# Cross-attention and expert kernel: values and sums of exponentials in one product, normalisations on GpSimd, steps reordered

## The chip, the cores and the metric

One core of one Trainium2 chip. The metric is the device time of one execution in microseconds. The kernel before took 198.07 us (median of three runs, 198.07 to 198.66). Its profiled execution took 197.83 us, of which 196.0 us are the span from the first to the last instruction.

## The reference, cut to what matters

For each of 16 batches of 256 tokens with 128 features there is a cross-attention onto 64 context rows, and then one feed-forward expert chosen per batch.

```python
x = x + xattn(layernorm(x), ctx, ctx)
x = x + ffn(layernorm(x))

def xattn(Q_input, K_input, V_input):           # 16 heads of 8 features
    Q, K, V = Q_input @ Wq.T + bq, K_input @ Wk.T + bk, V_input @ Wv.T + bv
    weights = softmax(Q K^T / sqrt(8))          # 256 tokens x 64 keys for each head
    return concat_heads(weights @ V) @ Wo.T + bo

def ffn(x):                                     # top-1 of 8 experts, for a whole batch
    top1 = argmax(mean_tokens(x) @ Wr + br)
    return relu(x @ W1[top1] + b1[top1]) @ W2[top1] + b2[top1]
```

## The kernel before

The work is a pipeline over 16 batches. Each engine has a queue written out by hand: a loop over steps t (`STEPS`, -3 to 19), and in each step pieces of work for several batches, guarded by `live(n)`. Semaphores join the queues; each engine runs its own strictly in order.

For batch n the attention starts in step n-3 (statistics of x on VectorE, L775 and L797). In step n-2, GpSimd forms 1/sqrt(var + eps) by a power (`rsqrt`, L298 and L301) and a shift (L317, L321), ScalarE normalises x (`normalise1`, L424), TensorE transposes it (L643), and ScalarE copies it out (L432). In step n-1 follows the query product (`project_q`, L496). ScalarE stores a high part of the query (`high_q`, L394), VectorE a low part (`low_q`, L696), and SP rearranges both by DMA into `q_stack` (`stack_q`, L242 and L245). In step n TensorE computes scores for the row maximum against `k_all` (`scores_for_max`, L511) in two halves that share two PSUM banks, VectorE reduces them (L704), TensorE transposes the maxima (L611), ScalarE copies them, and SP puts them into `q_stack` (L257). `k_all` holds eight masked copies of the keys, made by VectorE (`place_k`, L678), 256 columns each for the first four batches and 768 for the rest, in steps -2, 0 and 1. `k_diag` is built on GpSimd (`diag_k`, L307).

In step n+1 the transposed scores, with the maximum subtracted, come from `k_diag` and `q_stack` (`scores_t`, L533), and ScalarE takes the exponential (`exp_group`, L399), four instructions of 128x512. Rows are keys, so the softmax sum lies across partitions. `heads_product` (L564) is called twice, with tiles of 32 output columns of the array, accumulating over two groups: first with a constant mask of ones (`v_mask`), which gives the sums in `ps_q`, then with the masked values `v_diag`, which gives the numerators in `ps_pv`. `v_diag` is made for each batch on GpSimd (`diag_v`, L335). VectorE takes the reciprocal of the sums (L751) and multiplies (L768). The output projection (L655) and the residual with its bias (`add_bo` L327, L786) end the attention.

In step n+2 VectorE normalises the residual (L717, L731) with GpSimd's `rsqrt`, TensorE transposes it (L605), the routing logits follow (L628), VectorE picks the expert (L759, L779, L790) and SP loads its 578 KB (`load_expert`, L268). In step n+3 come the up product (`up`, L544) and the relu (L438), in step n+4 the down product (`down`, L553), the last sum (L744) and the store (L251).

On TensorE a step runs in this order: first half of the maximum products, first half of the transposed scores, query product, down product of an older batch, second halves, sums, transposes, values, logits, up product, transposes, up product, output projection. All eight PSUM banks have fixed roles (`ps_max`, `ps_pv`, `ps_q`, `ps_o`, `ps_ring`).

## Time and profile before

| | us |
|---|---|
| median of three runs | 198.07 |
| profiled execution | 197.83 |
| its span | 196.0 |
| TensorE busy | 163.3 |
| VectorE busy | 137.4 |
| ScalarE busy | 99.7 |
| GpSimd busy | 77.2 |

Busy times are sums over the span. A busy TensorE is not TensorE at its peak, since matmuls overlap and their ends are modelled. The granted clock is the share of full speed that TensorE was given in a stretch. A 32-bit float product appears as two matmul records. "Idle before" is the time for which an engine stood still ahead of an instruction, with what ended it.

### The profile page before, as it was taken

Reading aid. Unit: us, or ns where it says so; the run is one execution under the profiler, and the core shown is the slowest. Engines: PE = TensorE matmul, PEld = TensorE weight load, DVE = VectorE, ACT = ScalarE, POOL = GpSimd, SP = SyncE. Lnnn points to the kernel's source line nnn. Section 1 sums busy time; section 2 is a strip of 40 time slices with the busy share of each in tenths; the row PEclk is TensorE's granted clock in tenths of the full one; section 3 lists DMA queues with packets and bytes.
Section 4 is the critical chain, followed back from the end, with each engine's and each line's share of the span. In section 5 each row is a group of like instructions: output and inputs, shape, how many; then the busy total and the mean of one; then the engine's idle time right before and its main releaser. Section 6 shows DMA issues by size and latency. Waiting matters only on the chain.

```text
span 196.0 us, 4263 instructions
## 1 busy us (share of the span) xinstructions
PE 163.3 (83%) x1350; PEld 113.6 (58%) x1350; DVE 137.4 (70%) x392; ACT 99.7 (51%) x245; POOL 77.2 (39%) x157
## 2 busy tenths in 40 slices
PE   0449559387898989898989898989898989898894
PEld 0226532234385858585858484848484848575673
DVE  5185985988758686868686868686868685946400
ACT  3333244345564747474747474747474735363241
POOL 7408093094608080707070707070707141431120
PEclk9999975969699999999999999999999999999999
DMA  6993142020506160606060606060516060412540
GB/s 184 363 331 107 72 172 87 2 80 21 187 7 201 34 202 33 206 28 208 26 212 21 217 19 221 14 224 7 177 57 228 12 228 8 149 44 105 141 157 27
DMA packets 19510, 23.62 MB, mean 121 GB/s; under 512 B 1824, under 2 KB 14880, under 8 KB 19488
## 3 DMA queue, kind: packets, MB, share of 16 engines
q1 hardware_dynamic: 17648, 22.06, 34.1%
q10 hardware_dynamic: 1840, 1.29, 2.2%
q8 instruction: 11, 0.18, 0.4%
q14 instruction: 11, 0.09, 0.1%
HBM read 13.12 MB, written 2.10 MB: 78 GB/s over the span
## 4 chain that ended last, share of the span: by engine, by line
PE 73%; DVE 8%; ACT 8%; issue 5%; DMA 3%; POOL 1%; SPq 0%; DVEq 0%; ACTq 0%; POOLq 0%
PE ps_ring L544 14%; PE ps_pv L553 14%; PE ps_pv L564 9%; PE ps_max L511 7%; ACT probs_t L399 6%; PE ps_q L564 6%; PE ps_ring L533 4%; PE ps_q L496 4%; PE ps_o L655 4%; PE ps_o L605 3%; DVE k_all L678 3%; PE ps_max L611 2%; DVE negmax L704 2%; PE ps_q L643 2%; DMA x_sb<-in_x 2%
## 5 line engine op out<-in xcount | busy, mean ns | idle before, releaser
L399 ACT ACTIVATE probs_t<-ps_ring 128x512 f32<-128x512 f32 x64 | 36.1, 594 | 31.0 <-PE ps_ring L533 30.9
L704 DVE TENSOR_REDUCE negmax<-ps_max 128x8 f32<-128x512 f32 x64 | 41.5, 672 | 2.2 <-PE ps_max L511 2.2
L298 POOL TENSOR_TENSOR ve<-mv,eps_sb 128x2 f32<-128x2 f32 x32 | 6.5, 202 | 85.1 <-DVE mv L717 76.8
L751 DVE RECIPROCAL inv_sum<-ps_q 128x256 f32<-128x256 f32 x16 | 28.1, 1758 | 9.1 <-PE ps_q L564 9.1
L544 PE MATMUL ps_ring<-xn_t,ew 128*128 128x256 f32 x128 | 33.8, 391 | 0.2 <-DMA ew<-in_experts 0.2
L553 PE MATMUL ps_pv<-ew,hid_t 128*128 128x128 f32 x256 | 31.8, 277 | 0.5 <-ACT hid_t L438 0.5
L553 PEld LDWEIGHTS ps_pv<-ew,hid_t 128*128 128x128 f32 x256 | 30.8, 192 | 2.3 <-DMA ew<-in_experts 0.6
L438 ACT ACTIVATE hid_t<-ps_ring,ew 128x256 f32<-128x256 f32 x64 | 25.5, 479 | 9.6 <-PE ps_ring L544 9.6
L564 PE MATMUL ps_q<-probs_t,cst 128*32 128x256 f32 x256 | 22.6, 428 | 8.8 <-ACT probs_t L399 8.8
L544 PEld LDWEIGHTS ps_ring<-xn_t,ew 128*128 128x128 f32 x128 | 22.1, 190 | 2.7 <-issue 0.3
L301 POOL TENSOR_TENSOR rstd<-ve,minus_half 128x2 f32<-128x2 f32 x32 | 22.5, 704 | 2.5
L511 PE MATMUL ps_max<-k_all,q_parts 64*128 64x512 f32 x64 | 16.6, 515 | 6.7 <-DVE negmax L704 6.7
L786 DVE TENSOR_TENSOR x<-ps_o,x_bo 128x256 f32<-128x256 f32 x16 | 6.8, 424 | 21.7 <-PE ps_o L655 21.7
L346 POOL TENSOR_TENSOR x_b<-x,ew 128x256 f32<-128x256 f32 x16 | 11.6, 726 | 18.7 <-DMA ew<-in_experts 13.2
L564 PE MATMUL ps_pv<-probs_t,v_diag 128*32 128x256 f32 x256 | 18.8, 415 | 0.0
L564 PEld LDWEIGHTS ps_q<-probs_t,cst 128*32 128x32 f32 x256 | 5.2, 111 | 19.6 <-ACT probs_t L399 17.3
L643 PE MATMUL ps_q<-cst,xn 128*128 128x128 f32 x32 | 6.8, 298 | 11.4 <-ACT xn L424 7.6
L408 ACT ACTIVATE xn_t<-ps_o 128x256 f32<-128x256 f32 x16 | 6.1, 383 | 19.6 <-PE ps_o L605 19.6
L432 ACT COPY xn_t<-ps_q 128x256 f32<-128x256 f32 x16 | 6.0, 372 | 18.7 <-PE ps_q L643 18.7
L424 ACT ACTIVATE xn<-x_sb,shift,rstd 128x128 f32<-128x128 f32 x32 | 14.0, 483 | 2.8 <-POOL shift L321 2.8
L731 DVE TENSOR_SCALAR xn<-x,mv,rstd 128x128 f32<-128x128 f32 x32 | 10.6, 373 | 4.3 <-POOL rstd L301 2.7
L533 PE MATMUL ps_ring<-q_stack,k_diag 64*128 64x256 f32 x128 | 13.2, 285 | 0.0
(58 smaller groups left out, 227.7 us busy)
## 6 DMA issues: line engine op xcount, KB each, us to landing
q_stack<-q_parts SPq DMA_DIRECT2D x48, 128.0 KB, 2.1
ew<-in_experts SPq DMA_DIRECT2D x16, 320.0 KB, 3.2
ew<-in_experts SPq DMA_DIRECT2D x16, 258.0 KB, 2.7
out_y<-y_sb SPq DMA_DIRECT2D x16, 128.0 KB, 2.0
x_sb<-in_x SPq DMA_DIRECT2D x2, 768.0 KB, 9.6
k_stack<-k_parts SPq DMA_DIRECT2D x3, 384.0 KB, 3.1
ctx_sb<-in_ctx_t ACTq DMA_DIRECT2D x1, 768.0 KB, 10.9
x_sb<-in_x SPq DMA_DIRECT2D x1, 384.0 KB, 5.9
```

The lines of the kernel that those rows point to most:

```text
L301: nc.gpsimd.tensor_tensor(rstd[:, par], ve[:, par], minus_half[:].unsqueeze(2), ALU.pow).then_inc(rstd_done, 1)
L346: nc.gpsimd.tensor_tensor(x1_b2[:], x1[:, par], b2_of(par).unsqueeze(1).to_broadcast([P, QT, D]), ALU.add).then_inc(x1b2_done, 1)
L399: nc.scalar.activation(probs_t[:, 2 * g:2 * g + 2, :], SCORE_BANK[g][:], ACT.Exp, scale=SCALE).then_inc(exp_done, 1)
L424: nc.scalar.activation(xn1[:, par, q, :], x_sb[:, n, q, :], ACT.Identity, scale=rstd1[:, par, q, :], bias=shift1[:, par, q, :]).then_inc(x ...
L438: nc.scalar.activation(hid_t[:, c, :], UP_BANK[half][:, c % 2, :], ACT.Relu, bias=b1_of(par, c)).then_inc(hid_done, 1)
L511: nc.tensor.matmul(ps_max[i][:], q_parts[rows, par, 0, q * P:(q + 1) * P], k_all[rows, :, n * KEYS:(n + 1) * KEYS], start=True, stop=True) ...
L533: mm = nc.tensor.matmul(SCORE_BANK[2 * part + i][:, low, :], k_diag[rows, slot, n].rearrange("p h k -> p (h k)"), q_stack[rows, par, slot, ...
L544: mm = nc.tensor.matmul(UP_BANK[half][:, c % 2, :], ew[:, par, c * P:(c + 1) * P], xn2_t[:, par, :], start=True, stop=True)
L553: mm = nc.tensor.matmul(ps_pv[:, 0, q * P:(q + 1) * P], hid_t[:, c, q * P:(q + 1) * P], w2_of(par, c), start=(c == 0 and q == 0), stop=(c ...
L564: mm = nc.tensor.matmul(bank[32 * tile:32 * (tile + 1), part, :], weights(a, c), probs_t[:, c, :], start=(a == 0), stop=(a == 1), tile_pos ...
L704: nc.vector.tensor_reduce(negmax[:, par, q, i * 8:(i + 1) * 8], ps_max[i][:].rearrange("p (h k) -> p h k", k=KEYS), AX_X, ALU.max, negate= ...
L751: nc.vector.reciprocal(inv_sum[:], ps_q[:, 0, :]).then_inc(inv_done, 1)
```

## The change

- The values carry a second column beside each value column that is one for the keys of the same half: `v_all` is built once for all batches, by VectorE in two scalar-tensor-tensor instructions per four batches (`v_of`) and by one GpSimd copy for the ones (`one_columns`). One `heads_product` of eight matmuls without accumulation gives numerators and sums in alternating rows of `bank_g`.
- ScalarE copies that bank to `heads_sb` (`copy_heads`), and SP splits it with two DMAs of 128 KB, odd rows to `denom`, even rows to `numer` (`split_heads`). VectorE inverts `denom` (`invert_sums`), GpSimd multiplies (`normalise_heads`).
- Both layer normalisations are applied on GpSimd (`norm1`, `norm2`: subtract and multiply, two 128x128 tensor-scalar instructions each). ScalarE's `normalise1`, VectorE's normalisation and GpSimd's shift go.
- The maximum products use four banks and run in one go, as do the transposed scores. All banks get other roles.
- Attention of batch n ends in step n+3 (output projection, residual, second normalisation), routing is in step n+4, the expert in step n+5, the last sum in step n+6; `STEPS` ends at B + 6. On every engine the order within a step is new.
- Only four key copies of the first four batches stay on VectorE; the others go to GpSimd, in groups of 4, 6 and 6 batches, in steps -1, 1, 4 and 5, and `diag_k` in steps 0, 2, 3, 6 and 7. Two of the four loads of x are issued later.

The core of the diff:

```diff
+            def norm1(n):
+                par = n % 2
+                rsqrt(n, mv1, ve1, rstd1, st1_done, ve1_done, rstd1_done)
+                if n >= 2:
+                    pool.wait_ge(tr1_done, n - 1)
+                for q in range(QT):
+                    nc.gpsimd.tensor_scalar(xn1[:, par, q, :], x_sb[:, n, q, :], mv1[:, par, q, 0:1],
+                                            rstd1[:, par, q, :], ALU.subtract, ALU.mult).then_inc(xn1_done, 1)
...
+            def normalise_heads(n):
+                pool.wait_ge(inv_done, n + 1)
+                pool.wait_ge(numer_in, 16 * (n + 1))
+                if n >= 1:
+                    pool.wait_ge(o_proj, n)
+                nc.gpsimd.tensor_tensor(attn_t[:], numer[:], inv_sum[:], ALU.mult).then_inc(attn_done, 1)
...
             for t in STEPS:
+                if live(t - 3):
+                    add_bo(t - 3)
+                    normalise_heads(t - 3)
+                if live(t - 5):
+                    add_b2(t - 5)
                 if live(t + 2):
                     norm1(t + 2)
...
+                if t == 1:
+                    place_k(1, range(8))
+                if t == 2:
                     diag_k(1, 0)
+                if live(t - 3):
+                    norm2(t - 3)
+                if t == 3:
+                    diag_k(1, 1)
+                if t == 4:
+                    place_k(2, range(4))
+                if t == 5:
+                    place_k(2, range(4, 8))
...
+            def split_heads(n):
+                sp.wait_ge(heads_out, n + 1)
+                if n >= 1:
+                    sp.wait_ge(inv_done, n)
+                sp.dma_start(denom[:], heads_sb[1::2]).then_inc(denom_in, 16)
+                if n >= 1:
+                    sp.wait_ge(attn_done, n)
+                sp.dma_start(numer[:], heads_sb[0::2]).then_inc(numer_in, 16)
...
             for t in STEPS:
+                if live(t - 6):
+                    store_y(t - 6)
+                if live(t - 2):
+                    split_heads(t - 2)
+                if live(t - 4):
+                    load_expert(t - 4)
+                if live(t):
+                    stack_max(t)
                 if live(t + 1):
                     stack_q(t + 1)
...
+            def copy_heads(n):
+                act.wait_ge(pv_done, n + 1)
+                if n >= 1:
+                    act.wait_ge(numer_in, 16 * n)
+                    act.wait_ge(denom_in, 16 * n)
+                nc.scalar.copy(heads_sb[:], bank_g[:]).then_inc(heads_out, 1)
...
             for t in STEPS:
+                if live(t - 2):
+                    copy_heads(t - 2)
                 if live(t - 1):
                     exp_group(t - 1, 0)
+                    exp_group(t - 1, 1)
                 if live(t + 1):
                     high_q(t + 1)
...
                 if live(t - 1):
+                    exp_group(t - 1, 2)
+                if live(t - 5):
+                    relu(t - 5, 0)
                 if live(t):
                     max_transposed(t)
+                if live(t - 5):
+                    relu(t - 5, 1)
+                if live(t - 1):
+                    exp_group(t - 1, 3)
                 if live(t + 2):
                     xn1_transposed(t + 2)
+                if live(t - 3):
+                    xn2_transposed(t - 3)
...
+            def heads_product(n):
+                if live(n - 4):
+                    pe.wait_ge(y_done, n - 3)
...
+                pe.wait_ge(exp_done, GROUPS * (n + 1))
+                for c in range(PAIRS):
+                    tile, a = c % 4, c // 4
+                    mm = nc.tensor.matmul(bank_g[32 * tile:32 * (tile + 1), a, :],
+                                          v_all[:, n, c].rearrange("p r k -> p (r k)"), probs_t[:, c, :],
+                                          start=True, stop=True, tile_position=(0, 32 * tile))
+                mm.then_inc(pv_done, 1)
...
             for t in STEPS:
                 if live(t):
+                    scores_for_max(t)
+                if live(t - 2):
+                    heads_product(t - 2)
+                if live(t - 4):
+                    logits(t - 4)
                 if live(t - 1):
+                    scores_t(t - 1)
+                if live(t - 3):
+                    project_o(t - 3)
                 if live(t + 1):
                     project_q(t + 1)
...
+                if live(t - 5):
+                    up(t - 5, 0)
+                if live(t + 2):
+                    transpose1(t + 2)
...
+                if live(t):
+                    transpose_max(t)
...
+                if live(t - 5):
+                    up(t - 5, 1)
+                    down(t - 5, 0)
+                    down(t - 5, 1)
                 if live(t - 3):
+                    transpose2(t - 3)
...
             for t in STEPS:
+                if live(t - 6):
+                    add_y(t - 6)
                 if live(t):
+                    reduce_max(t, 0)
+                if live(t - 4):
+                    route_logits(t - 4)
                 if live(t):
+                    reduce_max(t, 1)
+                if live(t - 4):
+                    route_best(t - 4)
+                if live(t - 3):
+                    add_x1(t - 3)
                 if live(t + 1):
                     low_q(t + 1)
                 if t == 0:
                     low_k([1, 2])
+                    for quarter in range(3):
+                        v_of(quarter)
+                if t == 1:
+                    v_of(3)
+                if live(t - 3):
+                    stats2_of(t - 3)
+                if live(t + 3):
+                    stats1_of(t + 3)
                 if live(t - 2):
+                    invert_sums(t - 2)
```

## Rows read from the trace of the kernel before

**Rows 1.** The page: its head, and the chain by engine.
```profile
span 196.0 us, 4263 instructions
...
PE 73%; DVE 8%; ACT 8%; issue 5%; DMA 3%; POOL 1%; SPq 0%; DVEq 0%; ACTq 0%; POOLq 0%
```

**Rows 2.** Windows: length, busy PE, PEld, DVE, ACT, POOL, granted clock, DMA share, GB/s.
```profile
13.40:27.70 14.30, 9.96 (x55) 7.07 (x54) 10.72 (x22) 4.97 (x11) 7.09 (x13) 0.96 0.39 141
27.70:39.50 11.80, 8.07 (x54) 3.44 (x54) 8.76 (x21) 4.14 (x9) 3.69 (x4) 0.76 0.11 37
39.50:48.50 9.00, 7.38 (x58) 3.52 (x58) 7.32 (x23) 4.56 (x11) 6.17 (x10) 0.81 0.13 46
48.50:56.80 8.30, 7.65 (x60) 4.39 (x60) 4.93 (x11) 3.86 (x11) 3.59 (x8) 0.79 0.37 123
95.80:105.50 9.70, 9.10 (x83) 6.66 (x82) 7.66 (x23) 5.91 (x16) 4.01 (x9) 1.00 0.39 118
172.90:196.00 23.10, 18.47 (x141) 14.18 (x140) 8.30 (x30) 8.54 (x22) 4.58 (x8) 1.00 0.33 100
```

**Rows 3.** Timeline of TensorE over one repeating step: start, length (us), instruction, [idle before].
```profile
95.79 0.50 PE L511 MATMUL ps_max<-k_all,q_parts 64*128 64x512 f32 x2
...
99.54 0.64 PE L564 MATMUL ps_q<-probs_t,cst 128*32 128x256 f32 x8
100.78 0.64 PE L564 MATMUL ps_q<-probs_t,cst 128*32 128x256 f32 x8 [0.60 <-ACT probs_t L399]
101.35 0.44 PE L605 MATMUL ps_o<-cst,xn 128*128 128x128 f32 x2
...
101.94 1.07 PE L564 MATMUL ps_pv<-probs_t,v_diag 128*32 128x256 f32 x16
102.82 0.20 PE L628 MATMUL ps_o<-cst,tok_sum 128*1 128x8 f32 x2
...
105.54 0.50 PE L511 MATMUL ps_max<-k_all,q_parts 64*128 64x512 f32 x2
```

**Rows 4.** Costs by line and shape: busy us, mean ns | idle before.
```profile
L399 ACT ACTIVATE probs_t<-ps_ring 128x512 f32<-128x512 f32 x64 | 36.1, 594 | 31.0 <-PE ps_ring L533 30.9
L751 DVE RECIPROCAL inv_sum<-ps_q 128x256 f32<-128x256 f32 x16 | 28.1, 1758 | 9.1 <-PE ps_q L564 9.1
L301 POOL TENSOR_TENSOR rstd<-ve,minus_half 128x2 f32<-128x2 f32 x32 | 22.5, 704 | 2.5
L731 DVE TENSOR_SCALAR xn<-x,mv,rstd 128x128 f32<-128x128 f32 x32 | 10.6, 373 | 4.3 <-POOL rstd L301 2.7
L346 POOL TENSOR_TENSOR x_b<-x,ew 128x256 f32<-128x256 f32 x16 | 11.6, 726 | 18.7 <-DMA ew<-in_experts 13.2 <-DVE y_sb L744 5.5
L327 POOL TENSOR_TENSOR x_bo<-x_sb,cst 128x256 f32<-128x256 f32 x16 | 10.2, 636 | 0.0
L768 DVE TENSOR_TENSOR attn_t<-ps_pv,inv_sum 128x256 f32<-128x256 f32 x16 | 6.8, 425 | 0.8 <-PE ps_pv L564 0.7
L298 POOL TENSOR_TENSOR ve<-mv,eps_sb 128x2 f32<-128x2 f32 x32 | 6.5, 202 | 85.1 <-DVE mv L717 76.8 <-DVE mv L797 8.3
L307 POOL TENSOR_SCALAR k_diag<-k_stack,cst 128x3072 fp32r<-128x3072 f32 x2 | 5.8, 2904 | 0.0
L678 DVE TENSOR_SCALAR k_all<-k_parts,cst 128x768 fp32r<-128x768 f32 x8 | 4.4, 609 | 0.0
L307 POOL TENSOR_SCALAR k_diag<-k_stack,cst 128x1024 fp32r<-128x1024 f32 x2 | 2.4, 1194 | 4.6 <-DMA k_stack<-k_parts 4.6
```

**Rows 5.** Timeline of GpSimd: an operation usually of 0.19 us, beside VectorE's key copies.
```profile
25.97 0.58 POOL L317 TENSOR_TENSOR nm<-mv,minus_one 128x2 f32<-128x2 f32 x1
```

**Rows 6.** DMA issues: KB each, median us from issue to landing.
```profile
q_stack<-q_parts SPq DMA_DIRECT2D x48, 128.0 KB, 2.1
```

**Rows 7.** Timeline of the end: the last up product and the last sum.
```profile
189.19 1.89 PE L544 MATMUL ps_ring<-xn_t,ew 128*128 128x256 f32 x8
...
193.38 0.42 DVE L744 TENSOR_TENSOR y_sb<-ps_pv,x_b 128x256 f32<-128x256 f32 x1 [3.56 <-PE ps_pv L553]
```

More of the change, by code:

```diff
@@ L492, in project_v, with scores_for_max @@
                 mm.then_inc(v_proj, 1)
+            def scores_for_max(n):
+                par = n % 2
+                pe.wait_ge(qhi_done, n + 1)
+                pe.wait_ge(kall_dve, 1)
+                pe.wait_ge(kall_pool, group_of(n) + 1)
+                if n >= 2:
+                    pe.wait_ge(exp_done, GROUPS * (n - 2) + 2)
+                pe.wait_ge(xn1t_done, min(n + 2, B))
+                if n >= 1:
+                    pe.wait_ge(maxt_done, n)
+                for q in range(QT):
+                    for i in range(2):
+                        rows = slice(HALF * i, HALF * (i + 1))
+                        nc.tensor.matmul(flat(MAX_BANK[2 * q + i]), q_parts[rows, par, 0, q * P:(q + 1) * P],
+                                         k_all[rows, :, n * KEYS:(n + 1) * KEYS], start=True, stop=True
+                                         ).then_inc(smax_done, 1)
@@ new lines, in logits, with scores_t @@
+            def logits(n):
+                par = n % 2
+                pe.wait_ge(xn2t_done, n + 1)
+                if live(n + 4):
+                    pe.wait_ge(qlo_done, n + 5)
+                if n >= 1:
+                    pe.wait_ge(route_done, n)
+                nc.tensor.matmul(bank_q[0:1, 0, 0:NE], tok_sum[:, par:par + 1], const("wr"),
+                                 start=True, stop=True).then_inc(logit_done, 1)
+            def scores_t(n):
+                par = n % 2
+                pe.wait_ge(qstack_in[par], 48 * (n // 2 + 1))
+                pe.wait_ge(max_in[par], 16 * (n // 2 + 1))
+                pe.wait_ge(kdiag_done, 2 * (group_of(n) + 1))
+                if n == 0:
+                    pe.wait_ge(v_ready, 6)
+                if live(n + 1):
+                    pe.wait_ge(max_done, 4 * (n + 1) + 2)
+                for part in range(2):
+                    for low in range(2):
+                        for i in range(2):
+                            rows = slice(HALF * i, HALF * (i + 1))
+                            slot = 2 * part + low
+                            mm = nc.tensor.matmul(SCORE_BANK[2 * part + i][:, low, :],
+                                                  k_diag[rows, slot, n].rearrange("p h k -> p (h k)"),
+                                                  q_stack[rows, par, slot, :], start=True, stop=True)
+                            if low == 1:
+                                mm.then_inc(s_done, 1)
@@ new lines, in project_o @@
+            def project_o(n):
+                pe.wait_ge(attn_done, n + 1)
+                if live(n + 1):
+                    pe.wait_ge(heads_out, n + 2)
+                elif live(n - 3):
+                    pe.wait_ge(y_done, n - 2)
+                for q in range(QT):
+                    mm = nc.tensor.matmul(bank_g[:, 0, q * P:(q + 1) * P], attn_t[:, q * P:(q + 1) * P],
+                                          const("wo_t"), start=True, stop=True)
+                mm.then_inc(o_proj, 1)
@@ new lines, in v_of @@
+            def v_of(quarter):
+                dve.wait_ge(v_proj, quarter + 1)
+                bank = flat(V_BANKS[quarter]).rearrange("p (c h d) -> p c h d", c=4 * PAIRS, h=2)
+                bias = const("bv_row").rearrange("p (c h d) -> p c h d", c=4 * PAIRS, h=2)
+                mine = v_all[:, 4 * quarter:4 * (quarter + 1)].rearrange("p b c r k -> p (b c) r k")
+                for h in range(2):
+                    nc.vector.scalar_tensor_tensor(
+                        out=mine[:, :, HD * h:HD * (h + 1), 0], in0=bank[:, :, h, :],
+                        scalar=const_col("key_mask", h), in1=bias[:, :, h, :],
+                        op0=ALU.mult, op1=ALU.add).then_inc(v_ready, 1)
@@ new lines, in stats1_of @@
+            def stats1_of(n):
+                par = n % 2
+                for k, first in enumerate(XLOADS[:-1]):
+                    if n == first:
+                        dve.wait_ge(x_in[k], 16)
+                for q in range(QT):
+                    st = nc.vector.bn_stats(stats1[:, par, q, :], x_sb[:, n, q, :])
+                st.then_inc(st1_raw, 1)
+                dve.wait_ge(st1_raw, n + 1)
+                if n >= 2:
+                    dve.wait_ge(xn1_done, QT * (n - 1))
+                for q in range(QT):
+                    st = nc.vector.bn_aggr(mv1[:, par, q, :], stats1[:, par, q, :])
+                st.then_inc(st1_done, 1)
```

629 lines of the change are left out of this document (237 added, 392 removed).

## The prediction, made before the change was timed

> **What bounds the kernel now.** I read the page's head and chain first, then one repeating step on TensorE's timeline, then the windows by step, then the list of costs by shape. The chain runs through TensorE for 73% of a 196.0 us span, VectorE and ScalarE having 8% each [rows 1]. In the repeating part a step takes 9.75 us, from one batch's products for the maximum (95.79) to the next's (105.54) [rows 3]; in that step TensorE is busy 9.1, VectorE 7.66, ScalarE 5.91, GpSimd 4.01 us [rows 2]. So TensorE's own list is the step, and its one real hole is the 0.60 us within the sums of exponentials, where the second half waits for the last exponential [rows 3]. The start is another matter: the steps from 13.4 to 56.8 us take 14.3, 11.8, 9.0 and 8.3 us at granted clocks of 0.96, 0.76, 0.81 and 0.79 [rows 2]. There VectorE is the busy one (10.7 of 14.3, 8.8 of 11.8): it builds the large masked key copies of 609 ns each [rows 4]. The last 23.1 us from 172.90 are the drain [rows 2].
>
> **The separate sum pass goes.** From its start (99.54) to the second-layer transposes (101.35) it holds TensorE 1.81 us: 0.57 to 0.64 of work per half and the wait [rows 3]. The fused product has the sixteen passes and 32 columns of today's value product, which takes 0.88 us start to start (101.94 to 102.82) [rows 3]; ones fill columns that the mask used to zero. All else on TensorE stays: 9.75 - 1.81 = 7.94 us is the floor of a step. If the fused product cost 1.21 like the sums' two halves (0.64 + 0.57), the floor is 8.27; I take 0.88, since it is the same shape with alternating weights.
>
> **What is now between.** The fused result goes to SBUF by a ScalarE copy of 128x512; nearest is the exponential of that shape, 594 ns [rows 4]. ScalarE gives up two normalisations, so it stays near 6 us. The product ends 1.55 us into the step, the copy at 2.25; the output projection, which reuses that bank, comes up at 2.35 behind routing logits and scores. Almost no wait, but no slack. Then SP issues two 128 KB copies (like the query stack, 2.1 us to landing [rows 6]); sums are there at about 4.5, VectorE comes to its reciprocal (1758 ns [rows 4]) at 5.5 and ends at 7.2, and GpSimd multiplies at the start of the next step. The split costs nothing in a step while the landing stays under 3 us. Behind it on SP stand the expert load, the maxima and the query stack; SP issues at about 0.6 us each, some 6 of 8 us, and the nearest due one (the maxima, landing about 8.5) is wanted at 1.7 of the next step, about 10.
>
> VectorE loses two 373 ns normalisations and a 425 ns multiplication [rows 4]: 7.66 falls to 6.5. It is no bound.
>
> **GpSimd is the doubtful engine.** It has no 128x128 normalisation today. Its tensor-scalar with two column operands takes 1194 ns for 1024 and 2904 for 3072 elements [rows 4], that is 0.835 ns an element and 339 ns fixed: 446 ns for 128, an estimate. Bounds are VectorE's 373 ns below and the 1194 row above; I take 446, as it is the same form. A normalisation is then 202 + 704 [rows 4] with two hand-overs of 0.08, and 2 x 0.45: 1.96 us. A step on GpSimd: bias add 0.64 and head multiplication 0.64 to 0.73 (the 636 and 726 ns rows [rows 4]), expert bias 0.73, and 2 x 1.96: 6.0 us, under 7.94. Order matters more than the sum. The first normalisation ends at 1.35 + 0.73 + 1.96 = 4.05, wanted by its transposes at 4.4. The second starts when the statistics of the residual are done (output projection 2.9, VectorE's queue of maxima, routing, low query part: 5.0) and ends near 7.05, wanted at 7.65. It hides while one normalisation stays under about 2.4 us.
>
> The Trainium skill speaks against this move. "GPSIMD Engine Reference", section Engine selection, gives elementwise work to VectorE and calls GpSimd about 2 times slower for two inputs, one input being near line rate. By twice VectorE's row it would be an estimated 0.75 us each, 0.6 more in either normalisation: the first would end some 0.2 late, so 2 to 4 us on the whole.
>
> **A step of the repeating part.** I walked the queues once in order with these durations. ScalarE's last work of a step ends 0.4 before the next maxima products, the fourth exponential 0.65 before them, and the second half of the down projection waits 0.1 for its relu. Floor 7.94 plus such hand-overs (the present step loses a few tenths too): 8.3 us. Steps 8 to 15 take 8 x 8.3 = 66.4, against 77.1 from 95.8 to 172.9.
>
> **Start.** The first maxima products need eight key copies; four move to GpSimd, where 256 columns cost 553 ns by the same line, so both engines end about 13, as now. Running together they hinder each other: while VectorE made key copies, a 0.19 us operation on GpSimd took 0.58 [rows 5]; I allow that within the 13.4. Then, by what ends last:
> - Step 0, 7.5 us: TensorE's list (10 us now [rows 2], less 1.4 that belongs to the next step and one value quarter moved).
> - Step 1, 6.8: VectorE, with value parts before the next maxima, then exponentials and the third batch's transposes.
> - Step 2, 6.2: GpSimd, eight copies of 384 columns at 660 ns (5.3 us) and then a normalisation, which the query transposes await.
> - Steps 3 and 4, 7.6 each: the chain output projection, statistics, GpSimd's normalisation, transposes.
> - Step 5, 10.0, step 6, 8.7, step 7, 8.3: four key copies (2.6 us) in each of steps 4 and 5 and a diagonal (1.6) in 6 and 7 push GpSimd's multiplication and first normalisation past their due times by 1.4, 0.8, 0.4.
>
> Sum 62.7; at a clock of 0.8 in steps 1 to 3, as now, their 11 us of TensorE work add about 2.5. So 65.2 against 82.4 (13.4 to 95.8): much of it is that the big copies leave VectorE, and that expert work enters two steps later and is paid in the drain.
>
> **Drain.** From step 16's start: 6.4 us (TensorE's list without maxima, query and transposes), 6.7, 5.6, 4.7, then 1.0 of waiting for the last expert, and the last up, relu and down as in the present end, 189.19 to 193.38 and on to 196.0 [rows 7], 6.8: 31.2. It holds one fused chain (copy 0.6, split 2.1, reciprocal 1.76, GpSimd's bias add and product 1.3, and 2 us of normalisation) that no younger batch covers. Against 23.1: 8.1 more.
>
> **Sum.** -17.2 (start) - 10.7 (middle) + 8.1 (drain) = -19.8: a span of 176.2. The profiled execution took 197.83 with a span of 196.0, and the median is 198.07, so 1.8 to 2.1 are added: **178**.
>
> **Rivals.**
> 1. Hand-overs fail by about 1 us a step: the copy late for the output projection, or the second normalisation late for its transposes. Against it the slack above; for it, seven orders of waits that no trace shows. Twelve steps x 0.9 us: 183 to 190. Also here: a fused product of 1.21 us (+5).
> 2. GpSimd becomes the bound. At 1194 ns a normalising operation, its step is 2.1 + 2 x (1.06 + 2.39) = 9.0 us and, the first ending 1.1 late, TensorE's about 9.7: 191 to 197. Against it: that row has eight times the elements.
> 3. Slower than before: the same mechanism, further. Above 1.45 us for each of the four operations GpSimd's list is 9.9 us a step and the added drain and key copies are no longer paid back: 199 to 205. It decides from 1.45 us on, three times the estimate; there is nothing near in the rows, but the form at this size is unseen.
> 4. The change doesn't take the pass off the path: TensorE waits as long elsewhere and only the start gains, -17 + 8: 189. For this something must hold 9.75 us; none of the other engines' lists does. I count it with rival 1.
>
> **How the numbers follow.** Forecast (170 to 183) 0.68; still faster, with neither hand-overs nor clock loss (8 x 0.36 + 2.5 + 2.5 in the early steps = 8 less), 0.04; rivals 1 and 4, 0.16; rival 2, 0.06; within 0.3%, 0.02; rival 3, 0.04. A measurement of this kernel can tell about 0.3%. Faster 0.94, same 0.02, slower 0.04. The range 170 to 190 takes in the forecast's bounds and rival 1.
>
> **What would show it.** TensorE: a repeating step of 8.1 to 8.5 us, sixteen product passes a batch in 0.9 us, no hole before them. GpSimd: normalising operations of 0.4 to 0.5 us; over 0.8 the middle is wrong. ScalarE's copy 0.6 us, the output projection waiting under 0.2 for it. Start: the maxima of batch 8 near 78 us, with steps 5 and 6 the longest; drain 31 us. The forecast is wrong if VectorE's reciprocal waits for the split, or if the step is set by GpSimd.

## The result, and the profile after

The changed kernel took 201.87 us (median of 4 runs, 200.47 to 202.76) where the kernel before took 198.07 beside it: a ratio of 1.018, with an interval of 1.012 to 1.025. The forecast was 178.0 with a range of 170 to 190, so it was wrong in sign as well as in size. Times below leave out disturbed executions, those more than 1.5% above the fastest of the same kernel; the profiles of the kernel with the normalising pair alone and of the first run with both pairs are of such executions, so from them only single operations and the repeating step are relied on.

The page of the changed kernel, its head, the granted clock in 40 slices and the chain by engine, to be held against [rows 1]:

```profile
span 201.0 us, 3820 instructions
PE 151.8 (76%) x1094; PEld 110.9 (55%) x1094; DVE 122.9 (61%) x336; ACT 95.7 (48%) x229; POOL 150.3 (75%) x211
...
PEclk9999979757579559999999999999999999999999
...
POOL 38%; PE 30%; DVE 9%; issue 8%; DMA 6%; ACT 5%; SPq 2%; POOLq 0%; DVEq 0%; ACTq 0%
POOL k_all L336 11%; POOL xn L328 10%; POOL rstd L309 6%; POOL xn L319 5%; PE bank_g L597 4%; PE bank_g L650 4%; PE bank_g L555 3%; PE bank_a L540 3%; PE bank_q L607 3%; DVE stats L788 3%; DVE negmax L755 2%; PE bank_e L664 2%; DMA ew<-in_experts 2%; ACT q_parts L432 2%; PE bank_a L584 2%
```

GpSimd (POOL) had 1% of the chain before [rows 1]; now it has 38% and leads it. The two lines with the most are the key copies (L336) and the second normalisation (L328).

The changed kernel's windows, with the columns of [rows 2]: single early steps, then steps 0 to 7, steps 8 to 15, and the rest:

```profile
30.73:42.91 12.18, 4.28 (x35) 2.15 (x35) 6.64 (x16) 3.63 (x8) 11.99 (x13) 0.78 0.20 67
42.91:53.69 10.78, 6.70 (x41) 3.81 (x42) 6.29 (x15) 3.61 (x8) 6.03 (x10) 0.66 0.29 101
53.69:63.96 10.27, 6.19 (x43) 3.71 (x42) 6.74 (x19) 4.08 (x10) 7.66 (x12) 0.79 0.31 101
63.96:77.96 14.00, 11.65 (x67) 8.72 (x67) 6.86 (x20) 5.85 (x14) 13.03 (x17) 0.63 0.28 90
...
15.37:98.75 83.38, 58.31 (x379) 40.13 (x379) 50.84 (x132) 34.24 (x80) 70.27 (x87) 0.82 0.37 121
98.75:168.71 69.96, 64.61 (x523) 48.69 (x523) 54.53 (x148) 45.17 (x110) 52.83 (x83) 1.00 0.48 159
168.71:201.00 32.29, 25.77 (x186) 20.42 (x186) 11.13 (x38) 13.13 (x34) 14.54 (x23) 1.00 0.36 116
```

In step 2 (30.73 to 42.91) GpSimd is busy 11.99 of 12.18 us while TensorE is busy 4.28; in step 5 (63.96 to 77.96) it is 13.03 of 14.00. The repeating part did gain: 69.96 us for eight steps where 77.1 stood before, and the drain costs 32.3 where 23.1 stood. What did not come is the start: 83.4 us for steps 0 to 7, against 82.4 before and 65.2 in the forecast.

Why GpSimd is so long stands in the costs by line and shape of the changed kernel (columns of [rows 4]):

```profile
L319 POOL TENSOR_SCALAR xn<-x_sb,mv,rstd 128x128 f32<-128x128 f32 x32 | 25.3, 799 | 1.7
L328 POOL TENSOR_SCALAR xn<-x,mv,rstd 128x128 f32<-128x128 f32 x32 | 25.3, 799 | 1.7
L336 POOL TENSOR_SCALAR k_all<-k_parts,cst 128x384 fp32r<-128x384 f32 x16 | 19.6, 1251 | 0.0
L344 POOL TENSOR_SCALAR k_diag<-k_stack,cst 128x1536 fp32r<-128x1536 f32 x4 | 6.5, 1630 | 0.0
L336 POOL TENSOR_SCALAR k_all<-k_parts,cst 128x256 fp32r<-128x256 f32 x4 | 3.7, 938 | 0.0
```

A normalising operation takes 799 ns where I took 446; a key copy of 384 columns takes 1251 ns where I took 660, and of 256 columns 938 where I took 553. The diagonal copy of 1536 columns, also a tensor-scalar of GpSimd, takes 1630 ns, within 8 ns of what the forecast's line gives (339 + 1536 x 0.835 = 1622). So of three instructions of one name and one engine, one lies on the forecast's line and two lie far above it.

Where TensorE waits for them, on its timeline (start, length, instruction, [idle before]): the first maxima products, the query transposes of step 2, the output projection of step 5, and one repeating step.

```profile
15.37 0.76 PE L540 MATMUL bank_a<-k_all,q_parts 64*128 64x512 f32 x1 [3.18 <-POOL k_all L336]
...
40.41 0.69 PE L629 MATMUL bank_c<-cst,xn 128*128 128x128 f32 x2 [5.34 <-POOL xn L319]
...
69.86 1.22 PE L597 MATMUL bank_g<-cst,attn_t 128*128 128x128 f32 x4 [2.31 <-POOL attn_t L366]
...
117.63 1.07 PE L555 MATMUL bank_g<-probs_t,v_all 128*32 128x256 f32 x16
118.52 0.20 PE L567 MATMUL bank_q<-cst,tok_sum 128*1 128x8 f32 x2
119.00 0.35 PE L584 MATMUL bank_a<-q_stack,k_diag 64*128 64x256 f32 x1 [0.29 <-DVE negmax L755]
...
125.33 0.44 PE L664 MATMUL bank_e<-cst,xn 128*128 128x128 f32 x2 [0.26 <-POOL xn L328]
125.70 0.50 PE L540 MATMUL bank_a<-k_all,q_parts 64*128 64x512 f32 x1
```

And GpSimd's timeline at the first two of these places and in that repeating step:

```profile
11.42 3.69 POOL L336 TENSOR_SCALAR k_all<-k_parts,cst 128x256 fp32r<-128x256 f32 x4
...
27.90 9.80 POOL L336 TENSOR_SCALAR k_all<-k_parts,cst 128x384 fp32r<-128x384 f32 x8
...
38.78 1.58 POOL L319 TENSOR_SCALAR xn<-x_sb,mv,rstd 128x128 f32<-128x128 f32 x2
...
122.61 0.20 POOL L306 TENSOR_TENSOR ve<-mv,eps_sb 128x2 f32<-128x2 f32 x1 [1.36 <-DVE mv L794]
122.89 0.71 POOL L309 TENSOR_TENSOR rstd<-ve,minus_half 128x2 f32<-128x2 f32 x1
123.70 1.58 POOL L328 TENSOR_SCALAR xn<-x,mv,rstd 128x128 f32<-128x128 f32 x2
```

Eight key copies hold GpSimd from 27.90 to 37.70; the normalisation behind them ends at 40.36, and TensorE's transposes start at 40.41. A repeating step takes 8.73 us (116.97 to 125.70) and closes into a loop: scores, output projection and query product on TensorE, the high query part on ScalarE, the low part on VectorE (which stands still 0.52 us for the high one), the statistics of the residual behind it on VectorE's list, GpSimd's reciprocal root and two normalising operations, transposes, next maxima, next scores.

### The profile page after: what moved, and what is told of

The parts are those of the page before. It is cut to its first block, busy times and chain, and to the rows that moved or that the text cites. A ratio compares the mean times of both kernels' runs of the same rounds, so it can differ in the third digit from the quotient of the medians.

```text
span 201.0 us, 3820 instructions
## 1 busy us (share of the span) xinstructions
PE 151.8 (76%) x1094; PEld 110.9 (55%) x1094; DVE 122.9 (61%) x336; ACT 95.7 (48%) x229; POOL 150.3 (75%) x211
## 4 chain that ended last, share of the span: by engine, by line
POOL 38%; PE 30%; DVE 9%; issue 8%; DMA 6%; ACT 5%; SPq 2%; POOLq 0%; DVEq 0%; ACTq 0%
POOL k_all L336 11%; POOL xn L328 10%; POOL rstd L309 6%; POOL xn L319 5%; PE bank_g L597 4%; PE bank_g L650 4%; PE bank_g L555 3%; PE bank_a L540 3%; PE bank_q L607 3%; DVE stats L788 3%; DVE negmax L755 2%; PE bank_e L664 2%; DMA ew<-in_experts 2%; ACT q_parts L432 2%; PE bank_a L584 2%
## 5 line engine op out<-in xcount | busy, mean ns | idle before, releaser
L650 PE MATMUL bank_g<-ew,hid_t 128*128 128x128 f32 x256 | 34.4, 282 | 1.4 <-ACT hid_t L479 1.2
L650 PEld LDWEIGHTS bank_g<-ew,hid_t 128*128 128x128 f32 x256 | 30.9, 191 | 6.8 <-issue 4.7
L826 DVE RECIPROCAL inv_sum<-denom 128x256 f32<-128x256 f32 x16 | 27.6, 1726 | 1.0 <-DMA denom<-heads_sb 0.9
L319 POOL TENSOR_SCALAR xn<-x_sb,mv,rstd 128x128 f32<-128x128 f32 x32 | 25.3, 799 | 1.7
L328 POOL TENSOR_SCALAR xn<-x,mv,rstd 128x128 f32<-128x128 f32 x32 | 25.3, 799 | 1.7
L336 POOL TENSOR_SCALAR k_all<-k_parts,cst 128x384 fp32r<-128x384 f32 (+1 forms) x20 | 23.3, 1189 | 0.0
L755 DVE TENSOR_REDUCE negmax<-bank_a 128x8 f32<-128x512 f32 x16 | 11.0, 687 | 17.4 <-PE bank_b L540 15.1
L555 PE MATMUL bank_g<-probs_t,v_all 128*32 128x256 f32 x256 | 19.6, 429 | 0.5 <-DVE v_all L735 0.3
L479 ACT ACTIVATE hid_t<-bank_a,ew 128x256 f32<-128x256 f32 x32 | 13.4, 471 | 9.4 <-PE bank_a L617 9.4
L617 PE MATMUL bank_a<-xn_t,ew 128*128 128x256 f32 x64 | 17.7, 401 | 0.0
L617 PE MATMUL bank_b<-xn_t,ew 128*128 128x256 f32 x64 | 16.9, 387 | 0.0
L479 ACT ACTIVATE hid_t<-bank_b,ew 128x256 f32<-128x256 f32 x32 | 13.4, 471 | 3.1 <-PE bank_b L617 2.4
L664 PE MATMUL bank_e<-cst,xn 128*128 128x128 f32 x32 | 7.0, 303 | 10.3 <-POOL xn L328 10.2
```

Source lines behind the costliest of these rows:

```text
L319: nc.gpsimd.tensor_scalar(xn1[:, par, q, :], x_sb[:, n, q, :], mv1[:, par, q, 0:1], rstd1[:, par, q, :], ALU.subtract, ALU.mult).then_inc( ...
L328: nc.gpsimd.tensor_scalar(xn2[:, par, q, :], x1[:, par, q, :], mv2[:, par, q, 0:1], rstd2[:, par, q, :], ALU.subtract, ALU.mult).then_inc( ...
L336: st = nc.gpsimd.tensor_scalar(k_all[:, m, cols], k_parts[:, 0, cols].bitcast(F32), const_col("head_mask", m), None, ALU.mult)
L479: nc.scalar.activation(hid_t[:, c, :], UP_BANK[half][:, c % 2, :], ACT.Relu, bias=b1_of(par, c)).then_inc(hid_done, 1)
L555: mm = nc.tensor.matmul(bank_g[32 * tile:32 * (tile + 1), a, :], v_all[:, n, c].rearrange("p r k -> p (r k)"), probs_t[:, c, :], start=Tru ...
L617: mm = nc.tensor.matmul(UP_BANK[half][:, c % 2, :], ew[:, par, c * P:(c + 1) * P], xn2_t[:, par, :], start=True, stop=True)
```

## The experiments

Two theories stood at the start. A: GpSimd's tensor-scalar has a price by its pair of operations; the copies that were my rows are (multiply, add), the change uses (subtract, multiply) and a lone multiplication, and these are dearer. B: the price hangs on the shape (small operations are dear, whatever they do). Beside these stood two causes that would leave GpSimd innocent: the low granted clock of the early steps, and a pass of TensorE that was never on the path.

**The price by itself (probe_pairs).** At the end of its list GpSimd got ten operations on a scratch tile; they do nothing for the result and lengthen the kernel. In order: (multiply, add), (subtract, multiply), a lone multiplication and (multiply, subtract), each with 128 and then 256 columns, and (multiply, multiply) and (add, multiply) with 256.

```
+ nc.gpsimd.tensor_scalar(scratch[:, i, 0:w], x_sb[...][:, 0:w], col0, col1, a, b)
```

> The kernel after the change, with ten more GpSimd tensor-scalar instructions at the end of GpSimd's queue that write to a tile nobody reads (they lengthen the end). All have two dimensions; 128 and 256 columns each for (multiply, add), (subtract, multiply), (multiply alone), (multiply, subtract), and 256 columns for (multiply, multiply) and (add, multiply). Theory A, the price hangs on the pair of operations: (multiply, add) costs 0.45 us at 128 and 0.55 at 256 columns as the diagonal's line of 0.84 ns an element gives, the others 0.80 and 0.94 as the changed kernel's normalisations and key copies (2.44 ns an element). Theory B, it hangs on the shape (the diagonal has three dimensions and long rows): all pairs cost 0.80 and 0.94 alike.

GpSimd's timeline, in the order of that list:

```profile
196.12 0.45 POOL L410 TENSOR_SCALAR scratch<-x_sb,cst 128x128 f32<-128x128 f32 x1
196.55 0.55 POOL L411 TENSOR_SCALAR scratch<-x_sb,cst 128x256 f32<-128x256 f32 x1
197.09 0.79 POOL L412 TENSOR_SCALAR scratch<-x_sb,cst 128x128 f32<-128x128 f32 x1
197.86 1.22 POOL L413 TENSOR_SCALAR scratch<-x_sb,cst 128x256 f32<-128x256 f32 x1
199.06 0.61 POOL L414 TENSOR_SCALAR scratch<-x_sb,cst 128x128 f32<-128x128 f32 x1
199.65 0.92 POOL L415 TENSOR_SCALAR scratch<-x_sb,cst 128x256 f32<-128x256 f32 x1
200.56 0.79 POOL L416 TENSOR_SCALAR scratch<-x_sb,cst 128x128 f32<-128x128 f32 x1
201.34 1.21 POOL L417 TENSOR_SCALAR scratch<-x_sb,cst 128x256 f32<-128x256 f32 x1
202.53 0.56 POOL L418 TENSOR_SCALAR scratch<-x_sb,cst 128x256 f32<-128x256 f32 x1
203.07 0.55 POOL L419 TENSOR_SCALAR scratch<-x_sb,cst 128x256 f32<-128x256 f32 x1
```

At one shape, engine and input the pair of operations alone moves the time: 128 more columns cost 0.10 us with (multiply, add), 0.31 with a lone multiplication and 0.42 to 0.43 with a subtraction on either side. (multiply, multiply) and (add, multiply) cost as (multiply, add) does: 0.55 to 0.56 us for 256 columns. Theory A holds and B falls. One thing I had expected alike is not: with 128 columns a lone multiplication (0.61) is cheaper than a pair with a subtraction (0.79). It is still dearer than (multiply, add), though it is one operation less.

**The key copies back on VectorE (e3_keys_vector).** The calls that place the second and third group of copies leave GpSimd's program for VectorE's, at the same steps.

```
 GpSimd, step 1:  - place_k(1, range(8))         VectorE, step 1:  + place_k(1, range(8))
 GpSimd, steps 4, 5:  - place_k(2, ...)          VectorE, steps 4, 5:  + place_k(2, ...)
```

> The key copies of the last twelve batches go from GpSimd back to VectorE, in the same steps (1, 4 and 5); all else as after the change. Theory A, GpSimd's list sets the start: GpSimd loses 16 x 1.25 = 20 us, VectorE gains 16 x 0.41 = 6.6; steps 2, 5 and 6 fall from 12.2, 14.0 and 11.9 us to about 7, 10 and 9.5, so 10 to 13 us less: 189 to 192. Theory B, the start is lost to the new order of waits and to the low clock: within 4 us of the changed kernel, 198 to 202.

It took 193.5 and 195.5 us, 6 to 8 less than the changed kernel where 10 to 13 were expected. Step 2 fell from 12.2 to 9.3 us and step 5 from 14.0 to 10.0, but steps 3 to 7 took 9.7 to 10.6 each, and step 7 rose from 8.9 to 9.7. In this profile the first maxima also came 1.9 us later (17.24 instead of 15.37), ahead of every step that the edit touches. So the copies on GpSimd were one cause, and with the copies on VectorE the steps met something at about 10 us; what, this run does not show.

**The normalisations off GpSimd (e4_norms_back).** The first goes to ScalarE (scale and bias from small GpSimd operations), the second to VectorE behind its reciprocal.

```
- nc.gpsimd.tensor_scalar(xn1[...], x_sb[...], mv1[...], rstd1[...], ALU.subtract, ALU.mult)
+ nc.scalar.activation(xn1[...], x_sb[...], ACT.Identity, scale=rstd1[...], bias=shift1[...])
- nc.gpsimd.tensor_scalar(xn2[...], x1[...], mv2[...], rstd2[...], ALU.subtract, ALU.mult)
+ nc.vector.tensor_scalar(xn2[...], x1[...], mv2[...], rstd2[...], ALU.subtract, ALU.mult)
```

> Both normalisations go back: the first to ScalarE (with GpSimd's shift, after the high part of the query), the second to VectorE (behind the reciprocal); key copies stay on GpSimd. Theory A: GpSimd loses about 2.8 us a step, the step of the middle falls from 8.73 to 8.2 or 8.4, and steps 3 to 7 shorten by about 1 us each: 8 to 11 us less, 191 to 194. Theory B: the middle stays at 8.7 because the down product waits for its relu and the scores for the maxima, and the time is within 4 us of the changed kernel.

It took 198.78 us (198.16 to 200.35), a ratio of 1.002 (0.998 to 1.006) to the kernel before. The repeating step did not fall to 8.2 to 8.4 but rose to 9.15. TensorE, ScalarE, VectorE and GpSimd on the timeline of that kernel:

```profile
110.40 0.73 POOL L370 TENSOR_TENSOR attn_t<-numer,inv_sum 128x256 f32<-128x256 f32 x1 [0.45 <-DVE inv_sum L851]
110.40 0.81 DVE L844 TENSOR_SCALAR xn<-x,mv,rstd 128x128 f32<-128x128 f32 x1
...
115.90 0.87 ACT L475 ACTIVATE xn<-x_sb,shift,rstd 128x128 f32<-128x128 f32 x2
116.82 0.44 PE L645 MATMUL bank_c<-cst,xn 128*128 128x128 f32 x2 [0.47 <-ACT xn L475]
...
117.76 1.72 DVE L851 RECIPROCAL inv_sum<-denom 128x256 f32<-128x256 f32 x1
119.40 0.97 DVE L844 TENSOR_SCALAR xn<-x,mv,rstd 128x128 f32<-128x128 f32 x2
```

The second normalisation has become late because the 1.72 us reciprocal stands ahead of it, and the first because ScalarE comes to it late (TensorE waits 0.47). The miss is one of place and does not make GpSimd cheap; this run says only that moving work off an engine is no test of its price when the work lands behind something else.

**Both moves (e5_keys_norms_back).** The two edits above together.

> Both edits together: no key copies of the last twelve batches and no normalisation on GpSimd; the fused product, the split by DMA, the head multiplication on GpSimd and the deeper pipeline stay. Theory A: the two gains nearly add, 17 to 22 us less than the changed kernel, 180 to 185, with a start near what was forecast (batch 8 at about 80 us) and a drain of about 30 us. Theory B: 195 to 200.

200.38 us (199.63 to 202.28), ratio 1.013 (1.009 to 1.018); a repeating step of 9.15 as in the run before it. A miss of 15 to 20 us; by the unchanged repeating step the reason is the same, and VectorE now holds copies and normalisations at once. To test the price, the work has to stay in its place.

**The copies cheaper, in place (e6_keys_pair).** The mask is 0 or 1, so multiplying by it twice gives the same copy.

```
- ...tensor_scalar(k_all[...], k_parts[...], mask, None, ALU.mult)
+ ...tensor_scalar(k_all[...], k_parts[...], mask, mask, ALU.mult, ALU.mult)
```

> Only GpSimd's key copies change their pair of operations: (multiply, multiply) with the same 0-or-1 mask twice in place of (multiply alone), same values, same steps. By the ten isolated instructions (0.55 us for 256 columns) a copy should cost 0.55 us at 256 and 0.66 at 384 columns in place of 0.94 and 1.25: 11 us less on GpSimd. Theory A, GpSimd's list makes the long steps 2, 5 and 6: they lose 4 to 5, 3 and 2 us, in all 8 to 11: 191 to 194. Theory B, behind the list stands a loop of waits through output projection, residual, statistics, normalisation and transposes at a low clock, which holds the early steps near 10 us whatever the copies cost: the copies give no more than their move to VectorE did, 5 to 6 us: 196.

188.82 us (188.15 to 190.61), ratio 0.951 (0.942 to 0.960). The copies took 660 ns (384 columns) and 620 (256); step 2 fell from 12.2 to 7.0 us, step 5 from 14.0 to 10.7, step 6 from 11.8 to 9.9; the repeating step stayed at 8.72. One operation more in each instruction is 13 us less.

```profile
L336 POOL TENSOR_SCALAR k_all<-k_parts,cst 128x384 fp32r<-128x384 f32 x16 | 10.3, 660 | 0.0
```

**The normalisations cheaper, in place (e7_norms_pair).** A small GpSimd multiplication (0.20 us) makes the negated mean; it fits into the hand-over between the two operations ahead of the normalisation, whose starts lie 0.30 us apart with it and 0.28 without.

```
+ nc.gpsimd.tensor_tensor(nm[...], mv[...], minus_one[...], ALU.mult)
- ...tensor_scalar(xn[...], x[...], mv[...], rstd[...], ALU.subtract, ALU.mult)
+ ...tensor_scalar(xn[...], x[...], nm[...], rstd[...], ALU.add, ALU.mult)
```

> Only the normalisations change: the mean is negated by one 128x2 operation beside the variance, and the two instructions are (add, multiply). They should cost 0.45 us each in place of 0.80, so a normalisation ends about 0.6 us sooner. Theory B: the second normalisation lies on a loop of waits, and the step of the middle falls from 8.73 to 8.15 to 8.3 us, early steps by about 0.6 each, the drain by 1: 8 to 9 us less, 193 to 194. Rival C: TensorE's own list (7.94 and its waits for relus and maxima) holds the step at 8.6 or more: at most 3 us less, 199.

192.75 us (191.95 to 193.29), ratio 0.970 (0.962 to 0.977). The operations took 447 to 450 ns and the repeating step 8.25 us instead of 8.73.

```profile
L337 POOL TENSOR_SCALAR xn<-x,nm,rstd 128x128 f32<-128x128 f32 x32 | 14.0, 447 | 1.7
```

**Both pairs (e8_both_pairs, and once more as e12_both_pairs_again).** The two edits together.

> Both edits together, nothing else changed. If the price of GpSimd's pair of operations is what separates the changed kernel from the forecast of 178, most of the 24 us between them come back; by the two single edits 15 to 19 us: 183 to 187. If the loop of waits at a low clock holds the early steps, 188 to 191.

> The kernel with both pairs of operations, once more, beside the one with the eight extra products (which do nothing for the result) in each of steps 2, 3 and 4. Its times so far ran from 179.4 to 183.3 us, the shorter ones with a mean granted clock of 0.97 and the longer ones with 0.94. Theory A (the early steps are bound by hand-overs and by GpSimd, and the low granted clock is mostly hidden): median within 1 us of the kernel with extra products, and the profile has steps 0 to 7 in 65 to 68 us. Rival (the clock costs 3 to 4 us of the start, as the only profile of this kernel so far suggests, 70.8 against 64.9 us): median 2 to 4 us above the other.

179.59 us (179.41 to 180.53) and 181.91 (180.08 to 182.66), ratios 0.903 (0.895 to 0.912) and 0.915 (0.911 to 0.920): 20 to 22 us under the changed kernel, 16 to 19 under the one before, and inside the bounds of 170 to 183 that the forecast gave its main case. The two edits nearly add up (13.1 and 9.1 alone, 20.0 and 22.3 together). The windows of the second of these runs for steps 0 to 7, 8 to 15 and the rest:

```profile
15.07:82.40 67.33, 52.62 (x378) 36.44 (x378) 50.78 (x132) 33.51 (x80) 53.06 (x100) 0.90 0.46 150
82.40:148.58 66.18, 63.17 (x523) 48.42 (x522) 54.44 (x148) 45.32 (x110) 45.06 (x97) 1.00 0.52 170
148.58:180.10 31.52, 25.27 (x186) 20.31 (x186) 11.13 (x38) 12.89 (x34) 12.09 (x25) 1.00 0.37 119
```

The forecast had 65.2, 66.4 and 31.2 for these three.

**The clock (e9_both_warm, e13_both_warm_again, e11_extra_products_only).** Eight products of 128x128 are added to TensorE's list in each of steps 2, 3 and 4; they write a bank that is overwritten and do nothing for the result. In e9 and e13 they are added to the kernel with both pairs, in e11 to the changed kernel alone.

```
+ if t in (2, 3, 4):
+     pe.wait_ge(exp_done, GROUPS * (t - 1) + 3)
+     for k in range(8):
+         nc.tensor.matmul(bank_e[:, 1, 0:P], ident, const("wq_t"), start=True, stop=True)
```

> The kernel with both pairs changed, and eight extra 128x128 products on TensorE in each of steps 2, 3 and 4, ahead of its wait for the second normalisation, written to a part of a bank that is overwritten later; they do nothing but keep TensorE busy. If the low granted clock of steps 1 to 5 (0.63 to 0.79 after the change) lengthens the loop, the clock rises to 0.9 or more and each of three or four steps loses 0.5 to 1.5 us: 2 to 4 us less than without. If it doesn't, the time is the same within 1 us or up to 3 us longer.

> The same with the eight extra products in steps 2, 3 and 4. Theory A: 179.5 to 180.5, the same as without them within 1 us, only with less spread. Rival: 179.5 to 180.5, 2 to 4 us below the kernel without them.

> The changed kernel as it was timed (GpSimd's slow pairs kept), with only the eight extra products in each of steps 2, 3 and 4. Theory A, GpSimd's list sets steps 2, 5 and 6 and the clock only steps 3 and 4: 1 to 3 us less than 201.9, 199 to 201. Rival: the low clock makes the long start; then most of the early loss comes back, 10 us or more: 192 or less.

With both pairs: 179.76 us (179.45 to 180.43) and 181.41 (179.67 to 182.14), where the same kernel without the products took 179.59 and 181.91. As ratios to the kernel before, without and with them, the two comparisons give 0.903 and 0.906, then 0.915 and 0.914, with intervals that overlap: no difference that can be told. (Between the two I had set e9's steps 0 to 7, 64.9 us, beside 70.8 in the one profile of e8 and taken the difference for the clock's price; that was no fair comparison.) The extra products do raise the clock and shorten steps 3 and 4 together, from 18.7 us at a granted clock of 0.77 (e12) to 16.1 at 1.00 (e13). Steps 1 and 2 took 14.6 us in e13 instead of 12.9, so the sum of steps 0 to 7 is 66.1 against 67.3. Part of that is chance: step 1, which holds none of the products, had a clock of 0.77 in e13 and 1.00 in e12 and e9, and e9 took 13.2 us for the two steps.

On the changed kernel alone they gave 201.49 us (200.54 to 202.90) beside its 201.87, again no difference that can be told. That does not make the clock worth nothing. In this run TensorE's timeline has the first eight products, and the window of steps 3 and 4 is:

```profile
41.66 3.50 PE L708 MATMUL bank_e<-cst 128*128 128x128 f32 x16
...
45.09:62.55 17.46, 12.79 (x116) 9.12 (x116) 12.91 (x34) 7.81 (x18) 12.03 (x18) 1.00 0.33 108
```

Steps 3 and 4 took 17.5 us at a clock of 1.00, where they took 21.1 at 0.66 and 0.79 without the products. But the eight products of step 2 stand at its end, behind the transposes that waited for GpSimd, and step 2 took 14.0 us instead of 12.2. Steps 0 to 7 took 81.4 us against 83.4. What the higher clock gives and what the products cost are not separated here; together they don't move the time.

**Is the pass on the path at all? (e10_product_twice)** The kernel with both pairs and the extra products, with every fused product run twice, the second writing the same values again.

```
- for c in range(PAIRS):
+ for c in list(range(PAIRS)) + list(range(PAIRS)):
```

> The kernel with both GpSimd pairs changed and the extra products in steps 2 to 4, and the fused product run twice for every batch (same eight matmuls, same result), so TensorE again has the work of two passes. Beside the kernel with one product (179.8 us). If the pass that the change took away lies on TensorE's path, each of the steps from 5 on and some of the early ones gets 0.9 us longer, 10 to 15 us in all: 190 to 195. If the loop of waits sets the step and TensorE has room, at most 4 us: 184.

187.35 us (186.87 to 187.42), ratio 0.945 (0.943 to 0.948): 7.6 more than without the doubling in e9 and 5.9 more than in e13, between the two expectations. By step it is clear. TensorE's timeline and the window of one repeating step:

```profile
108.94 1.93 PE L565 MATMUL bank_g<-probs_t,v_all 128*32 128x256 f32 x32
110.70 0.20 PE L577 MATMUL bank_q<-cst,tok_sum 128*1 128x8 f32 x2
```

```profile
99.37:108.28 8.91, 8.80 (x83) 6.65 (x83) 7.06 (x21) 5.65 (x14) 5.80 (x14) 1.00 0.49 160
```

The doubled pass holds TensorE 1.76 us (108.94 to 110.70), 0.87 more than one. The step grows by 0.66, from 8.25 to 8.91, and shows no wait of TensorE any more: the 0.29 that it used to wait for the maxima is filled. In steps 5 and 6 the doubled pass costs nothing (10.0 and 8.9 us with and without it), as GpSimd sets them. So TensorE's list is 8.91 - 0.87 = 8.04 us long in the repeating part, and the pass is on the path there but for some 0.2 us a step.

## Why the prediction was wrong, by its own steps

**The step that failed** is one sentence of "GpSimd is the doubtful engine": "I take 446, as it is the same form." The rows I took the line from [rows 4] are tensor-scalars of GpSimd with two column operands, but their operations are (multiply, add); the change's are (subtract, multiply), and a lone multiplication in the copies. The diff shows both. The bounds were 373 and 1194 ns, and the truth, 799, lies between them, so the bound was sound and the choice inside it was not. Nor was the same doubt carried to the key copies, which got 660 and 553 ns with no upper bound at all and took 1251 and 938. By the single edits the copies were the larger part: 13.1 us came back with them, 9.1 with the normalisations.

What these two sizes did, in the profiled executions (us):

| stretch | before | forecast | after | both pairs (second run) |
|---|---|---|---|---|
| up to the first maxima | 13.4 | 13.4 | 15.4 | 15.1 |
| steps 0 to 7 | 82.4 | 65.2 | 83.4 | 67.3 |
| steps 8 to 15 | 77.1 | 66.4 | 70.0 | 66.2 |
| the rest | 23.1 | 31.2 | 32.3 | 31.5 |
| span | 196.0 | 176.2 | 201.0 | 180.1 |

Of the 24.8 us between forecast and result, 20.9 go when the two pairs are changed and nothing else is. The last column is the forecast's own schedule with the operations at about the price that it assumed. The 3.9 us that stay lie mainly before the first maxima (1.7) and in steps 0 to 7 (2.1). In the profile of e9, with the extra products, these stretches took 13.8 and 64.9 us and the span was 177.7; what makes the difference is open.

**The rule that was weighed.** The page "GPSIMD Engine Reference" of the Trainium skill (section Engine selection) calls GpSimd about twice as slow as VectorE in elementwise work with two inputs and near line rate with one. The estimate from the factor of two was 0.75 us, and the row says 0.799, so the number came out near although a normalisation has one tensor as input. By the runs it is not the count of inputs that decides here: with one tensor and two columns as inputs, the same normalisation takes 0.447 us with (add, multiply) and 0.799 with (subtract, multiply). What such a price would do was undersized as well: the prediction put 2 to 4 us beside 0.75 us, and the normalisations alone, made cheap in their place, gave back 9.1.

**Point by point:**
- The floor: right. Sixteen fused passes take 0.89 us start to start (117.63 to 118.52), forecast 0.88; TensorE's list is 8.04 us by the run with the doubled pass, forecast 7.94.
- The copy and the split: right. The copy takes 587 ns (forecast 594), the two copies out of SBUF land in 2.1 us, and the output projection follows the scores without waiting for either in the repeating step. The lines and the issue, on the page and in the view of DMAs of the changed kernel:

```profile
L447 ACT COPY heads_sb<-bank_g 128x512 f32<-128x512 f32 x16 | 9.4, 587 | 24.1 <-PE bank_g L555 24.1
...
numer<-heads_sb SPq DMA_DIRECT2D x16, 128.0 KB, 2.1
```

- The middle: 8.73 us a step instead of 8.3, and 8.25 with the cheaper pair. The slack was read rightly: the prediction let the second normalisation hide "while one normalisation stays under about 2.4 us"; it took 2.67 (122.61 to 125.28), and TensorE waited 0.26 for it.
- The start: the shape was right and the sizes were not. Steps 0 to 7 (us):

| | 0 | 1 | 2 | 3 | 4 | 5 | 6 | 7 |
|---|---|---|---|---|---|---|---|---|
| forecast | 7.5 | 6.8 | 6.2 | 7.6 | 7.6 | 10.0 | 8.7 | 8.3 |
| after | 8.1 | 7.2 | 12.2 | 10.8 | 10.3 | 14.0 | 11.8 | 8.9 |
| both pairs (second run) | 7.7 | 6.6 | 6.3 | 9.2 | 9.5 | 10.1 | 9.8 | 8.2 |
| the same with extra products (second run) | 8.2 | 7.2 | 7.5 | 8.1 | 8.1 | 10.0 | 8.9 | 8.3 |

  Step 2 was put down to "eight copies of 384 columns (5.3 us) and then a normalisation", and is that, with 9.8 us of copies. Steps 5 and 6 are set by GpSimd, as forecast. With copies of 660 ns step 5 takes the forecast's time; step 6 does so only in the run with the extra products (8.9 us, 9.8 without). The clock was allowed 2.5 us in steps 1 to 3. With both pairs it was low in steps 3 to 5 instead; steps 3 and 4 took 18.7 us, and 16.1 with the extra products at full clock, about that much less.
- The first maxima: 2.0 us late. TensorE waits 3.18 us for four copies that end at 15.1 instead of the forecast's 13 (11.42 + 3.69 on GpSimd's timeline of the changed kernel). With both pairs the copies take 2.3 to 2.6 us. In the second run the first normalisations came later, so its start does not measure them; in e9, where they came nearly as early as in the changed kernel, the copies ended at 13.57 and the first maxima began at 13.82.
- The drain: 32.3 us, forecast 31.2, and 31.5 with both pairs: right.
- VectorE: 6.8 us a step (54.53 over eight steps) where 6.5 stood; no bound, as said.

**The rivals.** The third, slower than before because GpSimd binds, is what came, with 0.04 of the chance. It had the engine right and the place wrong. It let the normalising operations alone grow, so that GpSimd's list would bind every step at 9.9 us, from 1.45 us an operation on. But in steps 8 to 15 GpSimd was busy only 52.8 of 70.0 us, and those steps were faster than before. GpSimd bound steps 2, 5 and 6 of the start, where the key copies had grown as well, and there 0.80 us a normalising operation was enough. The fourth (the pass is not on the path) falls for the repeating steps by the doubled pass. Of the first, what shows in a repeating step is the 0.29 us wait of the scores for the maxima, which the forecast's 0.36 of hand-overs covers, and the 0.26 us wait for the second normalisation, which goes with the cheaper pair. The range was too narrow by the prediction's own numbers: one operation's price was unknown between 373 and 1194 ns, the upper end gave 191 to 197, and the range ended at 190.

## What to carry to other kernels

A price belongs to the engine, the shape and the operations: before a row is taken as "the same form", its two operations have to be read in the code beside those of the new instruction, and where they differ the far bound belongs in the range for every instruction of that kind, not for one. When one engine receives work from several parts of a change, price them together, because each may hide alone and none may hide in the sum. And an operation is tested by making it cheaper in its place, as here by one more multiplication or a negated mean, and not by moving it to another engine, where it meets another queue.

## What the runs showed of the hardware

- GpSimd's tensor-scalar on 128 partitions of f32: 0.45 us (128 columns) and 0.55 (256) for (multiply, add); 0.56 and 0.55 (256 columns) for (multiply, multiply) and (add, multiply); 0.61 and 0.92 for a lone multiplication; 0.79 and 1.22 with a subtraction. One operation fewer can cost more.
- VectorE's normalising operation of 128x128, 373 ns before [rows 4], took 0.81 us at 110.40 in e4_norms_back, where GpSimd's multiplication of two tensors (0.73 us) began at the same moment; the one just before it in the same step took 0.25 us. That was seen beside each other and not tried apart.
- TensorE's granted clock was 0.66 in step 3 of the changed kernel, between its levels of 1.2 and 2.4 GHz and nearer the lower, after a step in which TensorE had been busy 4.28 of 12.18 us; with 24 products more in steps 2 to 4 it was 1.00 through steps 3 and 4, in that kernel and in the one with both pairs. The products bring their own cost, and in neither kernel did the time change by an amount that can be told.
